# One unit's sixteen routing scatters, paced by the next unit's matmul tiles

## The chip, the cores and the metric

The kernel runs on one core of a Trainium2 chip. The metric is the device time of one execution in microseconds (us), lower is better; several executions are timed and their median is taken. The engines are TensorE (PE, with its weight loads as PEld), VectorE (DVE), ScalarE (ACT), GpSimd (POOL) and SyncE (SP), which here only issues DMAs.

## The reference, cut to what matters

The reference is one transformer block over 8 sequences of 1024 tokens, 512 features: a modulated layer norm, causal attention with 16 heads, a residual, a second modulated layer norm, and a feed-forward part made of a shared MLP and a mixture of 32 experts with 4 of them chosen for each token. Only the routing matters for the change: each token's 4 choices get a place in their expert's list, and an expert takes the first 256 of them.

```python
topk_idx, topk_w = route_tokens(scores, bias_corr)          # 4 experts per token
e_flat = topk_idx.reshape(-1)
oh = jax.nn.one_hot(e_flat, E, dtype=jnp.int32)
pos = jnp.take_along_axis(jnp.cumsum(oh, axis=0) - 1, e_flat[:, None], axis=1)[:, 0]
valid = pos < CAP                                            # CAP = 256 places
xe = jnp.zeros((E, CAP, D)).at[e_flat, pos].set(flat[tok], mode='drop')
h = relu2(jnp.einsum('ecd,ehd->ech', xe, up_w))
ye = jnp.einsum('ech,edh->ecd', h, down_w)
shared = relu2(hidden_states @ shared_up_w.T) @ shared_down_w.T
```

## The kernel before, in words

The program has four stages, one after the other: the query, key and value projections, the attention, the stage "project" (output projection, shared MLP and routing), and the experts. The change lies in the stage "project", function `project_programs`. Each engine has a program of its own there, and the programs meet only through semaphores: `wait_ge` holds an engine's queue until a count is reached, `then_inc` raises it. An engine does its queue strictly in order.

The 8192 tokens are 16 units of 512 (`UNITS`), numbered u; a unit has 4 tiles of 128 tokens (`UT`). `steps` runs `body` once for each unit, on every engine. In the body of unit u, PE does: the gate logits of u; 8 "up" tiles of the shared MLP (`UP`, each 12 matmuls of 512 columns, L2194, each raises `up_done`); the output projection of the unit u+1 in 4 tiles (`project`, 12 matmuls each, each raises `proj_done`); the 14 small matmuls that count the places in the experts' lists (`places`); and the 4 "down" tiles of u (24 matmuls each). Between and inside the down tiles stand the transposes of unit u+1's normalised rows (`turn`, L2213): the first tile's after the second down tile, the second and third tiles' after the third down tile, the fourth one's inside the last.

DVE splits the activations into a high and a low part (`a_lo`, L2150), picks the experts in eight small steps between these (`choose`), then takes the projected tiles of unit u+1 into the residual and normalises them (`attend`: L145, L147, L149 and L151 for each tile, then L2028), then closes the down tiles, and last computes the places of unit u's choices (`give_slots`, L2131 writes them into `slot` and raises `slot_done`).

POOL, in the body of unit u, does: `modulate` (L1876 and L1878: scale and shift of three of the four normalised tiles of unit u+1; each raises `h_done`, for which PE's transposes wait), `normalise` (L1887 to L1892: division of the attention output of unit u+2 and its split), and then `scatter` (L1915): 16 indirect DMAs, each of which writes 128 (token, weight) pairs to the rows of `slot_info` that `slot` names; places out of bounds are dropped. They wait for `slot_done` of unit u, and so run when PE is already in the up tiles of unit u+1.

SP waits at the start of a body for the scatters of the unit before last (`scattered`), then raises `slot_free`, which lets DVE overwrite `slot`. The unit 14 (`UNITS - 2`) differs: its first 4 scatters stand ahead of `modulate`, because PE counts its places before the projection and not behind it.

Of the kernel before, what the change touches and what calls it, by code (L numbers as in the profile page):

```python
# [23 lines left out]
UT = UNIT // P  # L24
# [12 lines left out]
def raw(ap):  # L37

    return ap.bitcast(FP32)


CREDIT = 16
# [1598 lines left out]
def project_programs(nc, x, o_dram, inv_dram, mod_dram, woT, bo, gateT, bias, upT, downT, h2_dram, info_dram, out, late, bridge, relay, e_upT, e_downT):  # L1641


    UP = HS // P
# [3 lines left out]
    with ExitStack() as ctx:  # L1648
# [62 lines left out]
        mul_done, h_done, proj_done, att_done = late.mul_done, late.h_done, late.proj_done, late.att_done  # L1711
# [3 lines left out]
        up_done, relu_done, sq_done, ahi_done, alo_done = late.up_done, late.relu_done, late.sq_done, late.ahi_done, late.alo_done  # L1715
# [3 lines left out]
        UNITS = NB * HALVES  # L1719
# [2 lines left out]
        PT = UT - 1  # L1722
        TURNS = ((), (0,), (1, 2), ())
        SCATTERED_AHEAD = TOPK
        CHOSEN_AHEAD, PLACED_AHEAD = {0: (0, 1), 1: (2,), 2: (3,), 3: (4, 5)}, 4
        DOWN_AT = {0: 0, 1: 1, 3: 2, 4: 3}
        FIRST_CHOICE = {1: (1,), 5: (2,), 7: (3, 4, 5)}
# [2 lines left out]
        def steps(eng, body):  # L1730

            for half in range(HALVES):
                body(0, half, True)
            for b in range(1, LAST):
                for half in range(HALVES):
                    body(b, half, True)
            for half in range(HALVES):
                body(LAST, half, half + 1 < HALVES)
# [118 lines left out]
        def gpsimd(pool):  # L1857
            pool.wait_ge(bridge.pv_done, CREDIT + WEIGHED)
            pool.wait_ge(bridge.o_out[0], CREDIT + 16 * GROUPS)
            pool.memset(ones[:, :], 1.0).then_inc(pool_own, 1)  # L1860
            pool.memset(before[:, :], 1.0).then_inc(pool_own, 1)
            pool.wait_ge(pool_own, CREDIT + 2)

            pool.affine_select(out=before[:, :], in_=before[:, :], compare_op=ALU.is_gt, fill=0.0, base=0,
                               pattern=[[1, P]], channel_multiplier=-1).then_inc(pool_own, 1)

            pool.iota(earlier_i[:, :, :], pattern=[[1, NGR], [-1, NGR]], base=0, channel_multiplier=0)
            pool.iota(iota_i[:, :], pattern=[[1, NE]], base=0, channel_multiplier=0)
            pool.iota(tok_i[:, :], pattern=[[P, UT]], base=0, channel_multiplier=1).then_inc(pool_own, 1)

            def modulate(b, half):
                u = b * HALVES + half
                for t in range(PT):
                    pool.wait_ge(norm_done, CREDIT + UT * u + t + 1)
                    ht = h2[:, t, :]
                    pool.tensor_tensor(ht, ht, mod[:, 1, :], ALU.mult).then_inc(mul_done, 1)  # L1876
                    pool.wait_ge(mul_done, CREDIT + PT * u + t + 1)
                    pool.tensor_tensor(ht, ht, mod[:, 2, :], ALU.add).then_inc(h_done, 1)  # L1878

            def normalise(u):  # L1880

                pool.wait_ge(o_in, CREDIT + 16 * (1 + GH) * (u + 1))
                pool.sem_inc(mark, 1)
                for g in range(NG):
                    full = o_full[g % 2]
                    own = CREDIT + 3 * NG * (u - 1) + NG + 3 * g
                    pool.tensor_tensor(full[:, :], raw(o_lo[:, g, :]), raw(o_hi[:, g, :]), ALU.mult).then_inc(o_own, 1)  # L1887
                    pool.wait_ge(o_own, own + 1)
                    pool.sem_inc(mark, 1)
                    pool.tensor_copy(o_hi[:, g, :], full[:, :]).then_inc(o_own, 1)  # L1890
                    pool.wait_ge(o_own, own + 2)
                    pool.tensor_tensor(o_lo[:, g, :], full[:, :], raw(o_hi[:, g, :]), ALU.subtract).then_inc(o_own, 1)  # L1892

            normalise(1)
            relay.scope.give_credit(pool)

            def body(b, half, more):
                u = b * HALVES + half
                if u == UNITS - 2:
                    scatter(u, half, 0, SCATTERED_AHEAD)  # L1900
                if more:
                    modulate(*((b, 1) if half == 0 else (b + 1, 0)))
                if half == 0 and not (isinstance(b, int) and b == LAST) or half == 1 and more:
                    normalise(u + 2)
                scatter(u, half, SCATTERED_AHEAD if u == UNITS - 2 else 0, UT * TOPK)
                if not more:
                    pool.wait_ge(up_done, CREDIT + UP * UNITS)
                    pool.iota(relay.iota_i[:, :], pattern=[[1, NK]], base=0, channel_multiplier=0).then_inc(relay.iota_done, 1)

            def scatter(u, half, first, end):  # L1910

                pool.wait_ge(slot_done, CREDIT + u + 1)
                pool.sem_inc(mark, 1)
                for j in range(first, end):
                    pool.indirect_dma_start(  # L1915
                        info_dram[:, :], bass.IndirectOffsetOnAxis(slot[half][:, j:j + 1].bitcast(U32), 0),
                        info[half][:, j, :], None, bounds_check=SLOTS - 1, oob_is_err=False).then_inc(scattered[half], 16)

            steps(pool, body)
            pool.wait_ge(h2_out, CREDIT + 16 * UNITS)  # L1920
            for e in range(RELAY_RING):
                relay.gather(pool, e, e, h2_dram)
            experts.gpsimd(pool)
# [384 lines left out]
def build(nc, x, cT, wmod, wqkvT, bqk, bv, woT, bo, gateT, bias, sh_upT, sh_downT, e_upT, e_downT, out):  # L2308
    mod_dram = nc.dram_tensor("mod_rows", [NB + 1, 6, D], FP32, kind="Internal").ap()
    qk_dram = nc.dram_tensor("qk_parts", [4, NB * NG, P, S], FP32, kind="Internal").ap()  # L2310
    v_dram = nc.dram_tensor("v_rows", [NB * NG, S, P], FP32, kind="Internal").ap()
    o_dram = nc.dram_tensor("o_parts", [NB * NG, P, S], FP32, kind="Internal").ap()
    inv_dram = nc.dram_tensor("inverse_totals", [NB * NG, S // UNIT, GH, UNIT], FP32, kind="Internal").ap()
    h2_dram = nc.dram_tensor("h2_rows", [T + CAP, D], FP32, kind="Internal").ap()
    info_dram = nc.dram_tensor("slot_info", [SLOTS, 2], FP32, kind="Internal").ap()
    with ExitStack() as ctx:
        relay = Relay(nc, ctx)
        late = Late(nc, ctx)
        bridge = Bridge(nc, late, ctx)
        project = project_programs(nc, x, o_dram, inv_dram, mod_dram, woT, bo, gateT, bias, sh_upT, sh_downT, h2_dram, info_dram, out, late, bridge, relay, e_upT, e_downT)  # L2320
        bridge.place(nc, ctx)

        def attention_of(before):
            return attention_programs(nc, x, qk_dram, v_dram, o_dram, inv_dram, mod_dram, woT, bo, gateT, sh_upT, bridge, before)

        run_stages(nc, x, cT, wmod, wqkvT, bqk, bv, mod_dram, qk_dram, v_dram, h2_dram, info_dram, out, bridge, attention_of, project)
# [32 lines left out]
```

## Time and profile before

| | |
|---|---|
| median of 3 timed runs | 2979.07 us (2978.61 to 2992.30) |
| the profiled execution's own time | 2963.68 us |
| its span, first to last instruction | 2961.9 us |
| mean granted TensorE clock | 0.991 of full speed |
| busy share of PE, PEld, DVE, ACT, POOL | 97%, 73%, 74%, 45%, 62% |
| stage "project" in the span | about 1700 us to 2660 us |

The profiled execution is one execution; its time is the span and 1.8 us around it, and it lies 15.4 us under the median of the timed runs. All positions in this document are us from the start of the span. A busy share is a mean over stages with different limits, so the stage "project" is read from views of its own.

### The profile page before, as it was taken

The numbers are of one execution on the slowest core, as the hardware profiler recorded it, in microseconds if no ns is written. First come the engines' busy times: TensorE is split into PE (matmuls) and PEld (weight loads), VectorE is DVE, ScalarE is ACT, GpSimd is POOL, SyncE is SP. The second block draws the span as 40 slices with busy tenths as digits, with TensorE's granted clock in tenths as the row PEclk, the third lists the DMA queues.
The fourth block names the chain that finished last, engine by engine and source line by source line (L and its number), as shares of the span: only waits on it lengthen the run. The fifth ranks groups of instructions, "written<-read, shape, count | busy, mean of one in ns | idle before, by whom it ended". The sixth has DMA issues, their size and how long they took to land. (4 is left out here: it accounts for less than half of the span.)

```text
span 2961.9 us, 49807 instructions
## 1 busy us (share of the span) xinstructions
PE 2876.0 (97%) x16480; PEld 2159.7 (73%) x16480; DVE 2185.0 (74%) x5344; ACT 1342.0 (45%) x2436; POOL 1841.5 (62%) x1077
## 2 busy tenths in 40 slices
PE   8999999999999999999999989999999999989996
PEld 5788888766666666666666578888888888878775
DVE  6555555678878878788787688888888888857764
ACT  2222222256666666666666533323332333237664
POOL 1333222268888887888878156667666766755664
PEclk9999999999999999999999999999999999999998
DMA  7555555755566556655566242233323322249996
GB/s 254 207 183 202 189 191 184 226 135 117 132 137 138 117 117 136 137 134 117 121 138 153 85 143 90 83 103 111 100 76 110 115 89 83 75 129 238 239 232 115
DMA packets 281948, 420.53 MB, mean 142 GB/s; under 512 B 48463, under 2 KB 132687, under 8 KB 281742
## 3 DMA queue, kind: packets, MB, share of 16 engines
q1 hardware_dynamic: 259214, 384.22, 45.8%
q0 software_dynamic: 22528, 33.72, 6.0%
q8 instruction: 109, 1.79, 0.3%
q14 instruction: 97, 0.79, 0.1%
HBM read 263.38 MB, written 153.01 MB: 141 GB/s over the span
## 5 line engine op out<-in xcount | busy, mean ns | idle before, releaser
L247 DVE CUSTOM_DVE_ANT_0 att_ps_s<-att_ps_s,att_causal 128x512 f32<-128x512 f32 (+1 forms) x992 | 469.5, 503 | 173.5 <-PE att_ps_s L1304 169.6
L1166 ACT ACTIVATE att_pt<-att_ps_p 128x512 f32<-128x512 f32 (+1 forms) x1024 | 524.2, 588 | 140.1 <-PE att_ps_p L1389 107.1
L1304 PE MATMUL att_ps_s<-att_ks,att_qs 96*128 96x512 f32 x1488 | 511.7, 371 | 2.2 <-DVE att_lower L253 0.6
L1386 PE MATMUL att_ps_p<-att_qs,att_ks 98*128 98x512 f32 (+3 forms) x1536 | 495.6, 363 | 8.5 <-ACT att_pt L1166 7.9
L1098 POOL TENSOR_TENSOR att_pt<-att_pt 128x1024 f32<-128x1024 f32 (+2 forms) x153 | 331.2, 2165 | 161.0 <-PE att_ps_o L1330 139.2
L1105 POOL TENSOR_TENSOR att_gathered<-att_gathered,att_pt 128x2048 f32<-128x2048 f32 (+1 forms) x92 | 388.1, 4219 | 7.2
L1915 POOL DMA_INDIRECT slot_info<-ffn_info,ffn_slot x256 | 278.8, 1089 | 110.3 <-issue 76.5
L253 DVE TENSOR_REDUCE att_lower<-att_ps_s 128x1 f32<-128x512 f32 x496 | 339.5, 684 | 5.2 <-PE att_ps_s L1304 5.2
L1386 PEld LDWEIGHTS att_ps_p<-att_qs,att_ks 98*128 98x128 f32 x1536 | 270.6, 190 | 81.0 <-issue 34.7
L1304 PEld LDWEIGHTS att_ps_s<-att_ks,att_qs 96*128 96x128 f32 x1488 | 273.4, 189 | 74.8 <-DVE att_rowmax L247 28.5
L577 POOL TENSOR_TENSOR qkv_x<-qkv_x,qkv_mod 128x512 f32<-128x512 f32 x60 | 83.5, 1392 | 368.3 <-DVE qkv_x L671 368.3
L1330 PE MATMUL att_ps_o<-att_pt,att_vs 128*32 128x512 f32 (+3 forms) x3072 | 267.6, 489 | 0.0
L2194 PE MATMUL ffn_ps_m<-ffn_dn_hi,ffn_a_hi 128*128 128x512 f32 x512 | 205.5, 401 | 3.2 <-DVE ffn_att L145 2.6
L1330 PEld LDWEIGHTS att_ps_o<-att_pt,att_vs 128*32 128x32 f32 x3072 | 90.1, 109 | 157.8 <-issue 117.0
L2194 PE MATMUL ffn_ps_m<-ffn_hT_hi,ffn_up_hi_first 128*128 128x512 f32 x512 | 201.8, 394 | 0.0
L840 PE MATMUL qkv_ps_m<-qkv_hT_hi,qkv_w_hi 128*128 128x512 f32 x512 | 200.0, 391 | 1.4 <-DVE qkv_hT_lo L676 1.4
L2194 PE MATMUL ffn_ps_m<-ffn_dn_hi,ffn_a_lo 128*128 128x512 f32 x512 | 200.2, 391 | 0.0
L2194 PE MATMUL ffn_ps_m<-ffn_dn_lo,ffn_a_hi 128*128 128x512 f32 x512 | 199.9, 390 | 0.0
L2194 PE MATMUL ffn_ps_m<-ffn_hT_lo,ffn_up_hi_first 128*128 128x512 f32 x512 | 199.7, 390 | 0.0
L2194 PE MATMUL ffn_ps_m<-ffn_hT_hi,ffn_up_lo_first 128*128 128x512 f32 x512 | 199.7, 390 | 0.0
L840 PE MATMUL qkv_ps_m<-qkv_hT_hi,qkv_w_lo 128*128 128x512 f32 x512 | 199.4, 389 | 0.0
L840 PE MATMUL qkv_ps_m<-qkv_hT_lo,qkv_w_hi 128*128 128x512 f32 x512 | 199.3, 389 | 0.0
(311 smaller groups left out, 6600.2 us busy)
## 6 DMA issues: line engine op xcount, KB each, us to landing
att_qs<-qk_parts SPq DMA_DIRECT2D x96, 512.0 KB, 6.8
att_ks<-qk_parts SPq DMA_DIRECT2D x96, 512.0 KB, 12.9
qk_parts<-qkv_out_hi SPq DMA_DIRECT2D x128, 256.0 KB, 2.2
qk_parts<-qkv_out_lo SPq DMA_DIRECT2D x128, 256.0 KB, 2.4
qkv_x<-x SPq DMA_DIRECT2D x16, 1024.0 KB, 5.5
v_rows<-qkv_out_v SPq DMA_DIRECT2D x64, 256.0 KB, 2.3
att_vs<-v_rows SPq DMA_DIRECT2D x32, 512.0 KB, 16.1
o_parts<-att_o SPq DMA_DIRECT2D x64, 256.0 KB, 7.6
```

Source lines behind the costliest of these rows:

```text
L247: dve.tensor_tensor_reduce(part, part, self.causal[:, UNIT - (c1 - c0):UNIT], scale=1.0, scalar=MASKED, op0=ALU.add, op1=ALU.max, accum_ou ...
L253: dve.reduce_max(under[:, low:low + 1], part, axis=AX.X).then_inc(self.max_done, 1)
L577: pool.tensor_tensor(xt, xt, mod[:, 1, :], ALU.mult).then_inc(mul_done, 1)
L840: last = pe.matmul(ps_m[n % BANKS][:, :], w_part[:, k, (n % NG) * P:(n % NG + 1) * P], h_part[:, k, :], start=k == 0 and a + c == 0, stop= ...
L1098: pool.tensor_tensor(into, into, tile(c)[:, :, col:UNIT], ALU.add).then_inc(add_done, 1)
L1105: pool.tensor_tensor(into, into, tile(c)[:, :, col:UNIT], ALU.add).then_inc(add_done, 1)
L1166: act.activation(tile(c)[:, h, col:UNIT], ps_p[(NPROB * prev.g + n) % NP][:, col:UNIT], ACT.Exp, scale=float(HD) ** -0.5).then_inc(exp_don ...
L1304: pe.matmul(bank("s", cur.g, i)[:, 0:c1 - c0], qs[cur.slot][0:STACK, h, t * P:(t + 1) * P], ks[cur.slot][0:STACK, h, c0:c1], start=True, s ...
L1330: last = pe.matmul(ps_o[h * HD:(h + 1) * HD, col:UNIT], vs[group.slot][:, kt, h * HD:(h + 1) * HD], tile(c)[:, h, col:UNIT], start=kt == 0 ...
L1386: last = pe.matmul(part[:, i * (UNIT - col):(i + 1) * (UNIT - col)], ks[prev.slot][:, h + i, kt * P:(kt + 1) * P], qs[prev.slot][:, h + i, ...
L1915: pool.indirect_dma_start(info_dram[:, :], bass.IndirectOffsetOnAxis(slot[half][:, j:j + 1].bitcast(U32), 0), info[half][:, j, :], None, b ...
L2194: last = pe.matmul(bank, a[m], c[n], start=i + j == 0, stop=i + 1 == len(pairs) and j == 2)
```

## The change

The 16 scatters of a unit u, for u up to 13, no longer follow each other directly. Ten of them get a wait of their own in front: scatters 2, 3, 5, 6, 8 and 9 wait for the up tiles 2 to 7 of unit u+1 (counted from 0), and scatters 11, 12, 14 and 15 for the projected tiles 0 to 3 of unit u+2, which PE computes behind those up tiles. Scatters 0, 1, 4, 7, 10 and 13 have no wait of their own and follow the one in front of them. Number, content and order of the scatters stay as they are, and units 14 and 15 keep their single run.

```diff
         SCATTERED_AHEAD = TOPK
+        BEHIND_UP = {2: 2, 3: 3, 5: 4, 6: 5, 8: 6, 9: 7}
+        BEHIND_PROJECTED = {11: 0, 12: 1, 14: 2, 15: 3}
...
                 for j in range(first, end):
+                    if u < UNITS - 2 and j in BEHIND_UP:
+                        pool.wait_ge(up_done, CREDIT + UP * (u + 1) + BEHIND_UP[j] + 1)
+                    if u < UNITS - 2 and j in BEHIND_PROJECTED:
+                        pool.wait_ge(proj_done, CREDIT + UT * (u + 2) + BEHIND_PROJECTED[j] + 1)
                     pool.indirect_dma_start(
```

## Rows read from the trace of the kernel before

**Rows 1.** Page: busy us of each engine; the ending chain's shares by engine.
```profile
PE 2876.0 (97%) x16480; PEld 2159.7 (73%) x16480; DVE 2185.0 (74%) x5344; ACT 1342.0 (45%) x2436; POOL 1841.5 (62%) x1077
DMA 6%; issue 3%; POOL 1%; ACT 0%; PE 0%; POOLq 0%; DVE 0%; DVEq 0%; ACTq 0%
```
**Rows 2.** Windows by unit: us; busy PE, PEld, DVE, ACT, POOL; clock, DMA, GB/s.
```profile
1890.10:1949.40 59.30, 59.30 (x284) 48.21 (x283) 48.72 (x104) 19.35 (x34) 40.59 (x35) 1.00 0.29 89
...
2541.60:2603.40 61.80, 59.67 (x283) 48.05 (x282) 50.91 (x113) 19.46 (x34) 43.11 (x38) 1.00 0.17 57
```
**Rows 3.** Waits of PEld, 1771.6 to 2541.6: total us, times, longest. PE's view: none.
```profile
PEld ffn_ps_g L2237 <- issue: 4.6, 13, 0.4
PEld ffn_ps_pos L2225 <- issue: 3.4, 13, 0.3
```
**Rows 4.** Timeline of PE in one unit: start, duration, line, tiles.
```profile
1901.65 0.39 PE L2194 MATMUL ffn_ps_m<-ffn_hT_hi,ffn_up_lo_first 128*128 128x512 f32 x1
...
1912.53 0.39 PE L2194 MATMUL ffn_ps_m<-ffn_hT_hi,ffn_up_lo_first 128*128 128x512 f32 x1
...
1918.65 0.39 PE L2194 MATMUL ffn_ps_m<-ffn_wo_hi,ffn_o_lo 128*128 128x512 f32 x1
...
1923.41 0.39 PE L2194 MATMUL ffn_ps_m<-ffn_wo_hi,ffn_o_lo 128*128 128x512 f32 x1
...
1940.92 1.03 PE L2213 MATMUL ffn_ps_t<-all_ident,ffn_h 128*128 128x128 f32 x8
```
**Rows 5.** Timeline of POOL in the same unit: scatters (L1915), then modulate.
```profile
1896.58 1.03 POOL L1915 DMA_INDIRECT slot_info<-ffn_info,ffn_slot  x1 [1.21 <-DVE ffn_slot L2131]
...
1899.62 0.97 POOL L1915 DMA_INDIRECT slot_info<-ffn_info,ffn_slot  x1 [0.30 <-issue]
...
1909.46 1.48 POOL L1915 DMA_INDIRECT slot_info<-ffn_info,ffn_slot  x1 [0.30 <-issue]
...
1917.66 0.97 POOL L1915 DMA_INDIRECT slot_info<-ffn_info,ffn_slot  x1 [0.30 <-issue]
1930.33 1.52 POOL L1876 TENSOR_TENSOR ffn_h<-ffn_h,ffn_mod 128x512 f32<-128x512 f32 x1 [11.70 <-DVE ffn_h L2028]
...
1938.19 1.63 POOL L1878 TENSOR_TENSOR ffn_h<-ffn_h,ffn_mod 128x512 f32<-128x512 f32 x1
```
**Rows 6.** Timelines, same unit: DVE's slot write, ACT after an up tile, SP's load.
```profile
1895.55 0.17 DVE L2131 SCALAR_TENSOR_TENSOR ffn_slot<-ffn_place,ffn_over 128x16 int32<-128x16 f32 x1
...
1899.36 0.60 ACT L1968 ACTIVATE ffn_relu<-ffn_ps_m 128x512 f32<-128x512 f32 x1 [1.08 <-PE ffn_ps_m L2194]
...
1923.83 0.37 SPq L1756 DMA_DIRECT2D ffn_o_lo<-o_parts  x1
```
**Rows 7.** Timeline around unit 14's first scatters: PE, POOL, PE.
```profile
2575.39 0.39 PE L2194 MATMUL ffn_ps_m<-ffn_wo_hi,ffn_o_lo 128*128 128x512 f32 x1
...
2571.51 1.37 POOL L1915 DMA_INDIRECT slot_info<-ffn_info,ffn_slot  x1 [1.43 <-DVE ffn_slot L2131]
2574.74 0.97 POOL L1915 DMA_INDIRECT slot_info<-ffn_info,ffn_slot  x1 [1.87 <-issue]
...
2577.29 1.14 POOL L1915 DMA_INDIRECT slot_info<-ffn_info,ffn_slot  x1 [0.30 <-issue]
2584.63 1.51 POOL L1876 TENSOR_TENSOR ffn_h<-ffn_h,ffn_mod 128x512 f32<-128x512 f32 x1 [6.20 <-DVE ffn_h L2028]
...
2587.61 0.66 PE L2213 MATMUL ffn_ps_t<-all_ident,ffn_h 128*128 128x128 f32 x4 [0.95 <-POOL ffn_h L1878]
```
**Rows 8.** DVE line 2104 over the run: duration ns min/median/max, first and last start.
```profile
L2104 DVE TENSOR_SCALAR ffn_den<-ffn_den x16: 170/437/443, 1738.1 to 2619.8; 128x4 f32<-128x4 f32 x16
```
**Rows 9.** Windows of DVE's attend in two units: columns as in rows 2.
```profile
1916.34:1927.55 11.21, 11.21 (x63) 9.12 (x63) 10.76 (x17) 0.66 (x1) 1.94 (x2) 1.00 0.23 69
2570.61:2581.84 11.23, 11.23 (x51) 9.30 (x50) 10.79 (x18) 0.00 (x0) 4.44 (x4) 1.00 0.01 0
```
**Rows 10.** Waits, 1760 to 2640: ACT on DVE; total us, times, longest.
```profile
ACT ffn_relu L1968 <- DVE ffn_a_lo L2150: 40.7, 31, 2.1
```

## The prediction, made before the changed kernel was run

> **What bounds the kernel now.** Two views come first and mislead a little. On the page PE is busy for 97% of the span and POOL for 62%, and the chain that ended last names DMA, issue and POOL [rows 1]. But the shares of that chain add up to about 10% of the span: followed back from the last instruction it covers only the expert stage and the last unit's scatters, and says nothing of the stage that is changed. So the second step is a table of windows, one for each unit of the stage "project". A unit takes 59.2 to 59.3 us, and PE is busy for all of it, at full granted clock; only unit 14's window, 61.80 us, holds about 2.1 us of PE idle [rows 2]. The third view, the waits, says the same from the other side: between 1771.6 and 2541.6 us, 13 whole units, PE has no wait at all, and its weight loads have 8.0 us of "issue" in front of the transposed logits and the place counts, which name no other engine [rows 3]. The fourth is PE's pace. From 1901.65 to 1912.53 us there are 48 matmuls of 512 columns, 10.88/48 = 0.227 us each, and through that stretch POOL issues scatters; from 1918.65 to 1923.41 us there are 21, 4.76/21 = 0.227 us each, and POOL issues none (the last one began at 1917.66) [rows 4, 5]. PE sets the stage's time, it does not wait, and the scatters do not change its pace.
>
> What the reader should look for next is how far POOL's queue is from PE. PE meets POOL through `modulate`. In the unit of the rows its first instruction starts at 1930.33 us, set free by DVE after POOL had been idle for 11.70 us; its third tile is done at 1938.19 + 1.63 = 1939.82 us, and the transposes that need it start at 1940.92 us [rows 4, 5]. So PE has 1.10 us in hand there, and POOL another 11.70 us ahead of it.
>
> **The change part by part, steady units.** Removed: nothing. Added: 10 waits in each of 14 units, 140 in all, on POOL's queue alone. What moves is the scatters.
>
> When do they now run? Up tile 2 reaches ACT at 1899.36 us, and tile 3 ends one tile, 12 x 0.227 = 2.72 us, later, at about 1902.08 us [rows 4, 6]. POOL came to scatter 2 at 1899.62 us [rows 5], so the first wait is nearly met already and every later one holds: POOL now goes at PE's pace. Projected tile 3 is complete when SP issues the load behind it, 1923.83 us [rows 6]. From a fulfilled wait to the scatter's start I take what POOL took after DVE's slot write: 1896.58 - (1895.55 + 0.17) = 0.86 us [rows 5, 6]; SP's load after the same kind of wait came within a tenth, so this is the upper of two ends. Scatter 15 then starts at about 1924.69 us and lasts 0.97 to 1.48 us, the shortest and longest of the run [rows 5], so it ends by 1925.7 to 1926.2 us in place of 1918.6.
>
> What is queued behind it? `modulate`, which cannot start before DVE's 1930.33 us. The scatters' new end is 4.1 us ahead of that, and PE has 1.10 us more. Cost to PE: 0 in each of the 14 units; the cover is POOL's idle time of 11.70 us, which shrinks to between 4 and 5 us. `normalise` stands behind `modulate` and keeps its place. Without that cover, each us by which scatter 15 were later than 5.2 us would cost 14 us in all.
>
> The other users of the scatters: SP waits for them one whole unit later (`scattered` of the unit before last), and DVE overwrites `slot` only after that. They end some 7 us later with more than 30 us in hand (a unit is 59.3 us), so neither is late. The scatters' DMAs are the same ones.
>
> Can the change win something in these units? The run of scatters does touch DVE: the tiny L2104, which reads 4 numbers a row, takes 437 ns in most units and 170 at the least [rows 8], 0.27 us more. And ACT waits 40.7 us in all for `a_lo` [rows 10], part of which is DVE being late there. But PE waits for neither [rows 3]. The bound of a gain is the 8.0 us of rows 3, 14/13 of it for 14 units: 8.6 us; nothing in the trace ties that "issue" time to the scatters, so I take 0.
>
> **Unit 13 into unit 14.** This is the one place where POOL is not far off. Unit 14's first four scatters stand between unit 13's scatter 15 and `modulate`, and PE does wait for POOL there, 0.95 us at 2587.61 us [rows 7], so a delay goes to PE in full. Projected tile 3 ends with the matmul of 2575.39 us, at 2575.78 us. Scatter 15: 2575.78 + 0.86 = 2576.64 us, ending at 2577.61 to 2578.12. After 0.30 us the four begin, at 2577.91 to 2578.42 us. Before, they took 2577.29 + 1.14 - 2571.51 = 6.92 us, with one gap of 1.87 us where the others are 0.30 [rows 7]; without it 5.35 us. They end between 2583.3 and 2585.3 us, and `modulate` starts 0.15 us later at the earliest, against 2584.63 us. The delay is 0 to 0.9 us. I take the short scatter with the gap that the rows show: 2577.91 + 6.92 + 0.15 - 2584.63 = 0.35 us.
>
> **Sum.** On the profiled execution: 2963.68 + 14 x 0 + 0.35 = 2964.0 us. The timed runs' median lies 15.4 us above that execution for a reason that no view here shows, and which the change does not touch, so the forecast for the median is 2979.07 + 0.35 = 2979.4 us.
>
> **Rivals.**
>
> *DVE's attend is slowed (slower).* The last five scatters now stand beside `attend`, whose 16 large operations on the projected tiles lead straight to `modulate`. If each lost the 0.27 us that L2104 loses, that is 4.3 us; less PE's 1.10 us, 3.2 us a unit, 14 units, 45 us: 3024 us. It decides from more than four such losses a unit (1.10/0.27). For it: L2104 shows that a scatter can hold DVE up. Against it: the trace has this very overlap. Beside unit 14's `attend` four scatters ran, and its 16 operations took 11.23 us; in an ordinary unit, with two scatters at its start, 11.21 us [rows 9]. The Trainium skill (SBUF — State Buffer, "SBUF: two separate sides") says that a DVE operation with two SBUF inputs, as two of the four per tile are, and a GpSimd operation that reads SBUF shut each other out of a shared port pair for a whole instruction; by it, attend would be the wrong neighbour for scatters and this rival likelier, but the two windows do not show such a loss. Chance 0.05.
>
> *POOL's queue is late (slower).* The wake-up or a scatter costs so much more that scatter 15 ends over 5.2 us later than worked out. The same page also says that a GpSimd DMA cannot write its descriptors while DVE runs an operation on both ports, and gives about 3.1 us for one caught so; with that figure, as an estimate, scatter 15 would end at 1927.8 us, still ahead of `modulate`. Price 14 us for each us past the point, so 1 us too much already gives 2993 us. The shortest and longest scatter speak against it. Chance 0.02.
>
> *DVE and PE are relieved (faster).* The scatters no longer crowd the choosing of experts, `a_lo` comes earlier, and the "issue" time in front of PE's small matmuls goes: at the most 8.6 us, 2970.5 us, which is 0.29% and so still inside "no change". A gain over 0.5% (14.9 us) would need PE's own pace to change. Chance that one shows: 0.05.
>
> *The change doesn't do what it says.* If the waits were met before POOL came to them, the trace would be the old one; by tile 3's 1902.08 us against POOL's arrival at 1899.62 + 0.97 + 0.30 = 1900.89 us they are not. The time would be 2979 us either way, and it counts with the forecast.
>
> **How the numbers follow.** What a measurement of this kernel can tell from no change is about 0.5%, 15 us; the three runs before spread over 13.7 us by themselves. Forecast, with the small gain and the ineffective case in it: 0.88. Slower by over 0.5%: 0.05 + 0.02 = 0.07. Faster: 0.05, which includes a median that falls near the profiled execution's time. Known costs alone would give 2970.5 to 2980.0 us; the timed runs' own spread, up to 2992.3 us, and down towards the profiled 2963.7 us, is wider than these, so the range is 2966 to 2992 us. The rivals beyond it hold less than 1 in 10.
>
> **What the next profile would show.** Right: POOL's scatters of one unit stretch over some 29 us in place of 22, in ones and twos 2.7 us apart, the last beginning just after SP's load; `modulate` still set free by DVE, with POOL idle for 4 to 5 us before it; units still 59.2 us with no PE wait; unit 14's transposes waiting for POOL by 0.3 us more. Wrong: a wait of PE for L1878 in the ordinary units, an `attend` longer than 11.2 us, or matmuls at another pace than 0.227 us.

## The result, and the profile after

| | median, us | lowest to highest | runs |
|---|---|---|---|
| before | 2979.92 | 2974.70 to 2998.47 | 11 |
| after | 2966.97 | 2961.94 to 2977.57 | 11 |

The ratio of after to before is 0.9949, with a 95% interval of 0.9929 to 0.9969: 0.51% faster. The forecast was no change.

The two profiles do not show those 13 us. On the contrary, the profiled execution of before took 2963.68 us, less than any of the eleven timed runs beside it, and that of after 2977.57 us, the slowest of its eleven. The page after, busy times and the chain that ended last:

```profile
PE 2884.5 (97%) x16480; PEld 2166.7 (73%) x16480; DVE 2180.4 (73%) x5344; ACT 1344.2 (45%) x2436; POOL 1828.4 (61%) x1077
PE 78%; DMA 5%; POOL 5%; issue 5%; DVE 5%; ACT 2%; DVEq 0%; POOLq 0%; SPq 0%; ACTq 0%
```

The busy times answer to [rows 1]; the chain now leads through PE for most of the span, where the one of before had stopped early. The timeline of POOL, in the same unit as [rows 5]:

```profile
1906.43 1.03 POOL L1921 DMA_INDIRECT slot_info<-ffn_info,ffn_slot  x1 [1.21 <-DVE ffn_slot L2137]
1907.76 1.41 POOL L1921 DMA_INDIRECT slot_info<-ffn_info,ffn_slot  x1 [0.30 <-issue]
1909.95 0.97 POOL L1921 DMA_INDIRECT slot_info<-ffn_info,ffn_slot  x1 [0.78 <-PE ffn_ps_m L2200]
1912.67 1.16 POOL L1921 DMA_INDIRECT slot_info<-ffn_info,ffn_slot  x1 [1.75 <-PE ffn_ps_m L2200]
...
1934.43 0.97 POOL L1921 DMA_INDIRECT slot_info<-ffn_info,ffn_slot  x1 [1.75 <-PE ffn_ps_m L2200]
1940.19 1.52 POOL L1878 TENSOR_TENSOR ffn_h<-ffn_h,ffn_mod 128x512 f32<-128x512 f32 x1 [4.79 <-DVE ffn_h L2034]
```

The scatters stand in ones and twos over 29 us, set free by PE's tiles, and `modulate` is still released by DVE, after 4.79 us of idle POOL. Windows of the same unit and of unit 14 (columns as in [rows 2]):

```profile
1900.03:1959.25 59.22, 59.22 (x284) 48.14 (x283) 48.43 (x103) 19.38 (x34) 39.82 (x35) 1.00 0.29 90
...
2552.40:2614.20 61.80, 59.67 (x283) 48.03 (x282) 49.68 (x110) 19.47 (x35) 42.38 (x38) 1.00 0.17 57
```

Unit 14 around its first transposes, timeline of POOL and PE:

```profile
2594.48 1.51 POOL L1878 TENSOR_TENSOR ffn_h<-ffn_h,ffn_mod 128x512 f32<-128x512 f32 x1 [0.34 <-issue]
...
2597.46 0.66 PE L2219 MATMUL ffn_ps_t<-all_ident,ffn_h 128*128 128x128 f32 x4 [0.95 <-POOL ffn_h L1880]
```

So every unit is as long as before. SP's stores of a unit's result mark the stage's pace; in the profile after, the first and the last:

```profile
1782.43 0.40 SPq L1833 DMA_DIRECT2D out<-ffn_x  x1
...
2671.10 0.39 SPq L1833 DMA_DIRECT2D out<-ffn_x  x1
```

The same two stores in the first profile of before:

```profile
1771.64 0.40 SPq L1831 DMA_DIRECT2D out<-ffn_x  x1
...
2659.65 0.39 SPq L1831 DMA_DIRECT2D out<-ffn_x  x1
```

From the one to the other 888.67 us pass in after, and 888.01 us in before. The profiled execution of after was longer mainly because it came 10.8 us later to the first of them, ahead of everything that the change touches, at a mean granted clock of 0.987 against 0.991. By the two profiles the change does nothing; by the timed runs it gains 13 us. The experiments had to find out where.

### The profile page after: what moved, and what is told of

It reads as the page before. It is cut to its first block, busy times and chain, and to the rows that moved or that the text cites. A ratio compares the mean times of both kernels' runs of the same rounds, so it can differ in the third digit from the quotient of the medians.

```text
span 2975.7 us, 49807 instructions
## 1 busy us (share of the span) xinstructions
PE 2884.5 (97%) x16480; PEld 2166.7 (73%) x16480; DVE 2180.4 (73%) x5344; ACT 1344.2 (45%) x2436; POOL 1828.4 (61%) x1077
## 4 chain that ended last, share of the span: by engine, by line
PE 78%; DMA 5%; POOL 5%; issue 5%; DVE 5%; ACT 2%; DVEq 0%; POOLq 0%; SPq 0%; ACTq 0%
PE ffn_ps_m L2200 26%; PE qkv_ps_m L840 12%; PE att_ps_o L1330 7%; PE att_ps_s L1304 7%; PE att_ps_p L1386 7%; PE qkv_ps_m L844 6%; DMA out<-exp_y,exp_tok_add 4%; PE att_ps_s L1361 2%; POOL att_gathered L1105 2%; POOL att_pt L1098 2%; DVE att_ps_s L247 2%; PE att_ps_p L1389 2%; PE exp_ps_u L1607 1%; ACT att_pt L1166 1%; PE exp_ps_y L1623 1%
## 5 line engine op out<-in xcount | busy, mean ns | idle before, releaser
L1921 POOL DMA_INDIRECT slot_info<-ffn_info,ffn_slot x256 | 269.1, 1051 | 216.9 <-PE ffn_ps_m L2200 129.1
```

The source lines that it names most:

```text
L1921: pool.indirect_dma_start(info_dram[:, :], bass.IndirectOffsetOnAxis(slot[half][:, j:j + 1].bitcast(U32), 0), info[half][:, j, :], None, b ...
```

## The experiments

The kernels of one table ran on one chip, those of each table on another, and every ratio is against the kernel before on that chip. The letters of the theories stand for what each expectation says of them.

### The kernel before and the kernel after once more, and two other placings

`null5` is the kernel before unchanged, `after5` the kernel after. `up_only` keeps the up tiles' waits alone:

```diff
-        BEHIND_PROJECTED = {11: 0, 12: 1, 14: 2, 15: 3}
+        BEHIND_PROJECTED = {}
```

`one_run_later` keeps the run of 16 whole, and starts it behind up tile 4:

```diff
-        BEHIND_UP = {2: 2, 3: 3, 5: 4, 6: 5, 8: 6, 9: 7}
-        BEHIND_PROJECTED = {11: 0, 12: 1, 14: 2, 15: 3}
+        BEHIND_UP = {0: 4}
+        BEHIND_PROJECTED = {}
```

> The kernel before, timed against itself. Theory A (the pacing of the scatters itself wins about 13 us, in the units of the stage): ratio 1.000, its runs spread as those of the kernel before, and its time sits about 13 us above the paced kernel's at the same mean granted clock. Theory B (TensorE's half-clock stretches fall differently from execution to execution, and the timed difference is made of them): the ratio can come out up to 0.4% off 1 with nothing changed, and the time of each run follows its mean granted clock, some 3 us for each 0.001 of clock, on one line for both kernels.

> The changed kernel once more. Theory A: ratio 0.995 again (0.993 to 0.997), and at equal mean granted clock its runs are some 13 us under those of the kernel before. Theory B: the ratio lies anywhere from 0.993 to 1.003, and its runs and those of the kernel before lie on one line of time against mean granted clock; only how often a low clock occurs differs.

> Only the six waits behind the up tiles; scatters 10 to 15 follow in one run. Theory A with the gain in the up tiles: ratio 0.995; with the gain at the projected tiles: 1.000. Theory B: no relation to the part that is kept, anything from 0.995 to 1.002.

> The 16 scatters of a unit stay one run, but the whole run waits for up tile 4 of the next unit, so that it begins some 8 us later and ends at about 1927 where the modulate of the same unit starts at 1930. Theory A, if the spreading wins: ratio 1.000. If the mere moving away from the end of the place computation wins: 0.995. Theory B: 0.995 to 1.002, by the clock alone. In every theory the units take 59.2 us and PE does not wait for POOL.

| | median, us | ratio | 95% interval |
|---|---|---|---|
| kernel before on this chip (17 runs) | 3017.41 | | |
| null5 | 3016.68 | 0.9991 | 0.9971 to 1.0010 |
| after5 | 2971.01 | 0.9849 | 0.9826 to 0.9871 |
| up_only | 2963.93 | 0.9827 | 0.9805 to 0.9849 |
| one_run_later | 3056.16 | 1.0143 | 1.0117 to 1.0168 |

On this chip the gain is 1.5%, three times that of the first comparison and more than either theory had for after5 and up_only, and it is not chance: the unchanged kernel repeats itself. The kernel after takes what it took before (2971 against 2967 us); it is the kernel before that is 37 us slower here. The clock does not explain it (theory B): of the executions with a mean granted clock of 0.987, after5's took 2973.74 and 2971.34 us, and those of the kernel before 3017.97 and 3020.48 us. one_run_later missed both theories, which had its ratio at 1.002 at the most and its units at 59.2 us.

The first thing to read in its new trace is the waits, 1785 to 2560 us; these four lines have no counterpart in the first profile of before, nor in after, after5 and up_only:

```profile
ACT ffn_relu L1968 <- remote: 55.0, 24, 6.2
...
PE ffn_ps_t L2213 <- POOL ffn_h L1878: 14.9, 11, 2.1
PE ffn_ps_t L2213 <- DVE ffn_hT_lo L1996: 12.0, 10, 1.2
DVE ffn_att L145 <- remote: 10.4, 6, 2.8
```

"remote" means here that the signal which ended the wait came at a time at which no instruction of the core ended. A timeline of one unit of null5 shows what that is (PE, ACT, DVE and POOL in order of time):

```profile
1908.49 1.03 POOL L1915 DMA_INDIRECT slot_info<-ffn_info,ffn_slot  x1 [1.21 <-DVE ffn_slot L2131]
...
1913.40 0.39 PE L2194 MATMUL ffn_ps_m<-ffn_hT_hi,ffn_up_lo_first 128*128 128x512 f32 x1
1913.83 0.60 ACT L1968 ACTIVATE ffn_relu<-ffn_ps_m 128x512 f32<-128x512 f32 x1 [1.08 <-PE ffn_ps_m L2194]
...
1916.55 0.60 ACT L1968 ACTIVATE ffn_relu<-ffn_ps_m 128x512 f32<-128x512 f32 x1 [1.08 <-DVE ffn_a_lo L2150]
...
1918.10 1.13 POOL L1915 DMA_INDIRECT slot_info<-ffn_info,ffn_slot  x1 [0.30 <-issue]
...
1918.84 0.39 PE L2194 MATMUL ffn_ps_m<-ffn_hT_hi,ffn_up_lo_first 128*128 128x512 f32 x1
...
1921.65 0.60 ACT L1968 ACTIVATE ffn_relu<-ffn_ps_m 128x512 f32<-128x512 f32 x1 [3.46 <-remote]
...
1922.80 0.69 DVE L2150 TENSOR_TENSOR ffn_a_lo<-ffn_relu,ffn_a_hi 128x512 fp32r<-128x512 f32 x1 [0.96 <-ACT ffn_a_hi L1956]
...
1928.55 0.69 DVE L2150 TENSOR_TENSOR ffn_a_lo<-ffn_relu,ffn_a_hi 128x512 fp32r<-128x512 f32 x1 [0.49 <-ACT ffn_a_hi L1956]
...
1930.60 0.69 DVE L145 TENSOR_TENSOR ffn_att<-ffn_ps_m,ffn_bo 128x512 f32<-128x512 f32 x1 [1.36 <-PE ffn_ps_m L2194]
...
1944.60 1.51 POOL L1876 TENSOR_TENSOR ffn_h<-ffn_h,ffn_mod 128x512 f32<-128x512 f32 x1 [13.89 <-DVE ffn_h L2028]
...
1947.59 0.66 PE L2213 MATMUL ffn_ps_t<-all_ident,ffn_h 128*128 128x128 f32 x4 [0.67 <-POOL ffn_h L1878]
```

The up tile whose last matmul ended at 1913.40 + 0.39 = 1913.79 us was taken by ACT 0.04 us later. The tile that ended at 1918.84 + 0.39 = 1919.23 us was taken at 1921.65 us, 2.42 us later, though ACT had nothing else to do: `up_done` did not arrive. The semaphore's own record stands at 1921.62 us. From there the lateness travels: ACT's relu, DVE's `a_lo`, then `attend`, which is behind `a_lo` in DVE's queue, then `modulate`, and at last PE, which waits for POOL. `attend` (1930.60 us) was held up by a late signal of its own as well: the projected tile for which it waits ended at 1927.39 us, and its record stands at 1930.48 us. The view puts this wait down to PE, because another tile ended shortly before, so the "remote" lines do not hold all of the lateness. The scatters themselves take 0.97 to 1.47 us as ever.

The run had gone on for a while by then. The tile before the late one, 8 us behind the start of the first scatter, with six scatters begun, was taken at once (1916.55 us); the late one ended 10.7 us behind it, with eight begun. In 12 of null5's 14 units the first late signal is that of a tile 10.7 to 10.9 us behind the run's start. ACT's signals were not late: in null5 DVE's `a_lo` begins at most 0.08 us after the ACT instruction it waits for has ended, or after DVE itself is free.

The semaphore records allow a count. Units 0 to 13 have 172 up and projected tiles beside or near scatters. Counted as late is a signal recorded more than 0.6 us after the end of its tile's last matmul; tiles whose signal has no record (0 to 35 of them) are left out:

| kernel | late of 172 |
|---|---|
| before, first profile | 0 |
| after, after5, up_only | 0, 0, 0 |
| null5 | 64 |
| one_run_later | 36 |

The counts are not exact. Where records are missing, a record can belong to one tile or to the next. Assigned in order, each to one tile and with the least lateness, over the up tiles of units 1 to 14 and the projected tiles of units 1 to 15, the records give 65 for null5 (2.5 us late in the mean, 8.5 us at the most) and 41 for one_run_later, and for the kernels below counts within five of those in the tables. up_only and up_only_again then have two late signals each, of unit 15's projected tiles, by 0.7 to 1.4 us; the other zeros stay zero.

one_run_later is the kernel in which the run falls on the projected tiles, for which `attend` waits directly. Its waits of DVE, same stretch:

```profile
DVE ffn_att L145 <- remote: 42.5, 14, 4.2
```

And the price fits. SP's first and last store of the stage in null5, then in after5:

```profile
1777.51 0.40 SPq L1831 DMA_DIRECT2D out<-ffn_x  x1
...
2715.66 0.39 SPq L1831 DMA_DIRECT2D out<-ffn_x  x1
```

```profile
1771.79 0.40 SPq L1833 DMA_DIRECT2D out<-ffn_x  x1
...
2660.99 0.39 SPq L1833 DMA_DIRECT2D out<-ffn_x  x1
```

They are 938.15 and 889.20 us apart: 48.95 us, where the medians differ by 3017.41 - 2971.01 = 46.4 us. Windows over the same two stretches (columns as in [rows 2]) show how PE spent them, null5 first:

```profile
1777.51:2715.66 938.15, 892.29 (x4168) 717.08 (x4166) 707.17 (x1515) 292.28 (x510) 596.80 (x508) 0.99 0.29 91
```

```profile
1771.79:2660.99 889.20, 876.75 (x4167) 711.81 (x4165) 707.36 (x1515) 290.99 (x510) 588.39 (x508) 1.00 0.31 96
```

In null5 PE is idle for 45.86 us in place of 12.45, 33.4 us more, and busy for 15.5 us more with the same work. Nearly all of the first part are waits for POOL and DVE, to which the lateness had travelled. The second part is PE running slower: the granted clock is 0.50 (1.2 GHz) for 25 us of null5's stretch and for 5.5 us of after5's, which makes some 10 us of the 15.5 (an estimate: half of the difference). Here is one such place, near 2244 us in null5: a stop of PE in the middle of a projected tile, and a window shortly behind it:

```profile
2243.75 0.59 PE L2194 MATMUL ffn_ps_m<-ffn_wo_hi,ffn_o_lo 128*128 128x512 f32 x1 [1.26 <-issue]
```

```profile
2246.20:2249.61 3.41, 3.41 (x9) 2.65 (x8) 2.67 (x4) 2.62 (x4) 0.00 (x0) 0.50 0.00 0
```

So the gain is PE's late signals that are gone, and with them PE's stops and the stretches at the lower clock. No run separates these.

### What makes the signals late

The second group asks what in the run of scatters does it. `pool_filled` keeps POOL busy without DMAs:

```diff
                 for j in range(first, end):
+                    if u < UNITS - 2 and j < UT * TOPK - KEPT:
...
+                        pool.tensor_tensor(o_full[1][:, :], o_full[0][:, :], o_full[0][:, :], ALU.mult).then_inc(pool_own, 1)
+                        continue
```

> The kernel before, with 15 of a unit's 16 scatters (units 0 to 13) left out; in their place POOL does 15 products of 128x512 elements, each some 1.4 us with its wait, so that it is as long occupied in one stretch (some 21 us) but issues one DMA with 16 landing signals in place of 16 with 256. The places of fifteen choices in these units are not stored. Theory A (what delays PE's signals is the run of landing signals): no up_done or proj_done signal more than 0.6 us late, units 59 to 60 us, ratio to the kernel before as for the changed kernel, 0.98 to 0.99 on a chip where the changed kernel gains 1.5%. Theory B (it is POOL's being occupied 22 us on end, whatever with): signals late as before, units over 61 us, ratio 0.995 to 1.005. If the products slow DVE by the port that they share, attend takes more than the 11.2 us of the kernel before, and the run can't be read for A.

`quarter_rows` keeps 16 scatters, over a quarter of the partitions:

```diff
+                    rows = P if u >= UNITS - 2 else 32
...
-                        info_dram[:, :], bass.IndirectOffsetOnAxis(slot[half][:, j:j + 1].bitcast(U32), 0),
+                        info_dram[:, :], bass.IndirectOffsetOnAxis(slot[half][0:rows, j:j + 1].bitcast(U32), 0),
```

> The kernel before, with each scatter of units 0 to 13 over 32 of its 128 partitions: a quarter of the descriptors, but 16 scatters in one run and 16 landing signals for each, as before. Three quarters of the places are not stored. Theory A (landing signals, 256 a run): signals late as before or, if a scatter becomes shorter and the run denser, more so; ratio 0.99 to 1.01. Theory C (the descriptors and their writes): less than a quarter as many late signals, units under 60.5 us, ratio 0.98 to 0.99. Under A with a run that becomes less than half as long the loss could shrink too, since fewer of PE's signals fall beside it: then the share of signals late among those that fall beside the run decides, not the time.

`eight_and_eight` has `BEHIND_UP = {8: 5}` and `runs_of_four` has `BEHIND_UP = {4: 2, 8: 4, 12: 6}`, both with no wait on projected tiles.

> The changed kernel with one pause in place of ten: scatters 0 to 7 in one run, scatters 8 to 15 in another from up tile 5's end. Theory A with a backlog that builds up: in the kernel before the first late signals came after some six to seven scatters of the run, so a few signals are late by under 3 us, at the end of each run; ratio 0.983 to 0.993. If lateness starts at once with any two scatters in a row: as many late as before, ratio 0.995 to 1.0, and then the six in a row of up_only should have been late too, which they were not.

> The changed kernel with three pauses: four scatters at once, four more behind up tiles 2, 4 and 6 each. Theory A with a backlog: no signal late by more than 0.6 us, units 59.2 us, ratio 0.98 to 0.987, as for the kernel with the up tiles' part of the change alone. If singles and pairs are needed: ratio over 0.99.

| | median, us | ratio | 95% interval | late of 172 |
|---|---|---|---|---|
| kernel before on this chip (15 runs) | 3014.24 | | | |
| pool_filled | 3095.69 | 1.027 | 1.0227 to 1.0314 | 0 |
| quarter_rows | 3097.07 | 1.0283 | 1.0234 to 1.0331 | 50 |
| eight_and_eight | 2986.44 | 0.9907 | 0.988 to 0.9934 | 31 |
| runs_of_four | 3013.53 | 0.9996 | 0.9973 to 1.0019 | 56 |

pool_filled missed as a time, for the reason that its expectation had named: the products hold up DVE. Not attend, as written there, but `a_lo`, which runs beside them:

```profile
L2159 DVE TENSOR_TENSOR ffn_a_lo<-ffn_relu,ffn_a_hi 128x512 fp32r<-128x512 f32 x93 | 90.0, 967 | 53.8 <-ACT ffn_a_hi L1965 49.4
```

One takes 967 ns where null5's take 693. The Trainium skill (SBUF — State Buffer, "SBUF: two separate sides") says that a DVE operation with two SBUF inputs and a GpSimd operation that reads SBUF shut each other out; this row agrees. Its signals can still be read: none of PE's is late beside a POOL that is busy all the time. So it is not POOL's being occupied.

quarter_rows missed too: I had 0.99 to 1.01 for landing signals and 0.98 to 0.99 for descriptors, and it became 1.028. Waits of ACT and a group of POOL:

```profile
ACT ffn_relu L1969 <- remote: 123.3, 20, 13.3
```

```profile
L1916 POOL DMA_INDIRECT slot_info<-ffn_info,ffn_slot x188 | 184.0, 979 | 70.1 <-issue 57.9 <-DVE ffn_slot L2132 12.2
```

With a quarter of the rows a scatter takes 979 ns in place of 1087 in null5, the run is denser, and a "remote" wait costs ACT 6.2 us in the mean (123.3/20) in place of 2.3 (55.0/24). So it is not the number of rows: with fewer of them it became worse. That the number of scatters in a stretch of time decides fits this, but a run that is a tenth denser and costs nearly three times as much per wait does not show it. PE itself stands still here too, without a wait that the profile shows, where null5 has two such stops of 2.3 us in all:

```profile
PE ffn_ps_m L2195 <- issue: 41.6, 41, 2.4
```

runs_of_four looks like a refutation, four in a row and no gain, until its timeline of POOL is read:

```profile
1905.81 1.14 POOL L1921 DMA_INDIRECT slot_info<-ffn_info,ffn_slot  x1 [0.30 <-issue]
1907.25 1.13 POOL L1921 DMA_INDIRECT slot_info<-ffn_info,ffn_slot  x1 [0.30 <-issue]
...
1911.25 1.14 POOL L1921 DMA_INDIRECT slot_info<-ffn_info,ffn_slot  x1 [0.30 <-issue]
1912.69 1.37 POOL L1921 DMA_INDIRECT slot_info<-ffn_info,ffn_slot  x1 [0.31 <-issue]
```

Four scatters take 5.6 us and two tiles 5.4 us, so every wait was met when POOL came to it: the fourth and fifth scatter, the eighth and ninth, stand 0.30 us apart like all others. The run is whole, and so is the loss. eight_and_eight has one real pause of some 2.4 us, about half of the late signals and about half of the gain (28 us, where up_only had 53 on its chip).

### Which DMAs do it

`one_scatter_left` leaves 15 of the 16 scatters out, with nothing in their place. `small_loads_on_sp` adds to that a run of 30 small DMAs on SP's queue in each unit:

```diff
+                        sp.wait_ge(up_done, CREDIT + UP * (u + 1) + 2)
+                        for n in range(SMALL):
+                            sp.dma_start(spare_dram[u, n, :, :], bo_sb[0:32, 0:2]).then_inc(consts, 16)
                         sp.wait_ge(proj_done, CREDIT + UT * (u + 2))
```

`before_again` is the kernel before, `up_only_again` the up tiles' part.

> The kernel before with 15 of a unit's 16 scatters (units 0 to 13) left out and nothing in their place; the places of fifteen choices in these units are not stored, so the expert stage gathers other rows and its time isn't compared. Theory A (a run of scatters delays PE's signals): no up_done or proj_done signal over 0.6 us late, units 59.2 us, ratio to the kernel before 0.98 to 0.99 if the kernel before is again near 3015 us on this chip, 0.995 to 1.0 if it is near 2965 us. If PE's signals are late for another reason: units over 61 us with them left out.

> The kernel with one scatter left, and in units 0 to 13 SP issues 30 DMAs of 32 pieces of 8 bytes each in one run from up tile 2's end, each with 16 landing signals; POOL has nothing in that stretch. With the 0.5 us that SP's issues of the loads after projection stand apart, that is some 15 us of 32 landing signals a us, against 12 a us in the run of scatters. Theory A1 (the landing signals of any DMA delay PE's): up_done and proj_done late by over 0.6 us beside the run, in a quarter or more of the 192, units over 61 us. Theory A2 (it takes DMAs that POOL makes itself, with its queue): none late, units 59.2 us, ratio as for the kernel with one scatter left.

> The kernel before unchanged, for its trace on this chip. If the lateness belongs to the run of scatters on any chip: up_done or proj_done late in some 50 to 80 of 192, units 61.5 to 63 us, span near 3015 us. If it belongs to some chips or executions alone: as in the first profile, none late, units 59.2 us, span near 2962 us.

> The changed kernel with the up tiles' waits alone, once more, as the one that could beat both kernels. Theory A: units 59.2 us, median 2960 to 2970 us whatever the kernel before takes on this chip; ratio 0.98 to 0.987 if that is near 3015 us.

| | median, us | ratio | 95% interval | late of 172 |
|---|---|---|---|---|
| kernel before on this chip (7 runs) | 3013.31 | | | |
| one_scatter_left | 2959.95 | 0.9829 | 0.9786 to 0.9872 | 0 |
| small_loads_on_sp | 3397.21 | 1.1265 | 1.1217 to 1.1313 | 0 |
| before_again (1 run) | 2999.15 | | | 60 |
| up_only_again | 2962.57 | 0.9835 | 0.9795 to 0.9876 | 0 |

one_scatter_left shows about what there is to win (its expert stage gathers other rows, so its whole time is only a guide), and up_only_again, on the same chip, comes within 2.6 us of it. The time of small_loads_on_sp says nothing on the question: the loads of the next unit queued behind the small DMAs, and PE waited for what POOL makes of them:

```profile
PE ffn_ps_m L2201 <- POOL ffn_o_lo L1897: 254.9, 9, 32.3
```

But beside those 30 DMAs no signal of PE was late. A run of small DMAs on another queue is not enough.

Three kernels more: `plain_pool_dmas` puts plain DMAs of POOL in place of 15 scatters, `fours_with_gaps` makes the pauses real, `before_third` is the kernel before.

```diff
                 for j in range(first, end):
+                    if u < UNITS - 2 and j < UT * TOPK - 1:
+                        pool.dma_start(spare_dram[u, j, :, :], info[half][:, j, :]).then_inc(scattered[half], 16)
+                        continue
```

```diff
+        BEHIND_UP = {4: 3, 8: 6}
+        BEHIND_PROJECTED = {12: 1}
```

> The kernel before with 15 of a unit's 16 scatters (units 0 to 13) replaced by plain DMAs that POOL issues, 128 pieces of 8 bytes each to rows of a spare tensor, in one run; the places of fifteen choices in these units are not stored. If any run of DMAs that POOL makes delays PE's signals: waits put down to no instruction (remote) of ACT on up tiles of 40 us or more in the profile, units over 61 us, ratio 0.995 to 1.02. If it takes the indirect kind: none, units 59.2 us, ratio as with one scatter left, 0.98 to 0.987. If the plain ones take POOL much less than 1 us each, the run is shorter and denser; then the share of signals late among those beside the run decides.

> The changed kernel with three pauses of which each is real by the times of the kernel with one run: four scatters at once (done some 8 us after the first starts), four from up tile 3's end, four from up tile 6's, four from projected tile 1's. If four in a row are too few to delay a signal: no remote waits, units 59.2 us, ratio 0.98 to 0.987. If a backlog is carried over a gap of 2 to 3 us: as with eight and eight, units 59 to 62 us, ratio 0.988 to 0.995.

> The kernel before unchanged, once more, for its trace. Late signals in some 50 to 80 of 192 and a span of 2997 to 3020 us if they belong to it on this chip; none and a span near 2962 us if an execution as in the first profile comes up.

| | median, us | ratio | 95% interval | late of 172 |
|---|---|---|---|---|
| kernel before on this chip (14 runs) | 2984.59 | | | |
| plain_pool_dmas | 2963.64 | 0.9942 | 0.9923 to 0.9961 | 0 |
| fours_with_gaps | 2967.05 | 0.9943 | 0.9921 to 0.9964 | 0 |
| before_third (1 run) | 2977.58 | | | 28 |

On this chip the kernel before is some 30 us faster than on the others, and the trace shows the same lateness, in fewer signals. Waits of before_third, and SP's two stores:

```profile
ACT ffn_relu L1968 <- remote: 11.8, 3, 6.2
DVE ffn_att L145 <- remote: 5.4, 7, 0.9
```

```profile
1771.33 0.39 SPq L1831 DMA_DIRECT2D out<-ffn_x  x1
...
2675.35 0.39 SPq L1831 DMA_DIRECT2D out<-ffn_x  x1
```

The stores of fours_with_gaps:

```profile
1772.60 0.40 SPq L1833 DMA_DIRECT2D out<-ffn_x  x1
...
2661.14 0.39 SPq L1833 DMA_DIRECT2D out<-ffn_x  x1
```

904.02 us, against 888.54 us: 15.5 us, where the medians differ by 17.5 us and the two profiled executions by 12.5 us. The ratio is that of the first comparison. The plain DMAs stood in a run too, and denser, 15 in 8 us:

```profile
1897.24 8.02 POOL L1917 DMA_DIRECT2D spare<-ffn_info  x15 [0.93 <-DVE ffn_slot L2135]
```

None of PE's signals was late beside them, on a chip where 28 were beside the scatters. So of what was tried, scatters alone do it. But the plain run is over after 8.02 us, and in null5 most first late signals came only 10.7 us behind the run's start (8.5 us at the earliest in eight_and_eight). Whether a longer run of plain DMAs would do it too was not tried. In fours_with_gaps' unit near 1900 us the first two fours were 0.78 us apart and the later pauses over 3 us; none late, but on the chip with the smallest effect, so this does not say that eight in a row are harmless: in eight_and_eight they were not.

## Why the prediction was wrong

**The step that failed** is in the sum: "The timed runs' median lies 15.4 us above that execution for a reason that no view here shows, and which the change does not touch". The first half was true and the second was not. The new traces of before, on three chips, show what such a reason can be, late signals of PE that the run of scatters makes, and that is what the change takes away: of the 15.4 us, 13 went. The profiled execution on which every row stood had none of 172 late, and lay 11 us under the fastest of eleven timed runs. I had written the warning down and filed it as noise. I also let it set the chances: 0.05 for a gain of more than 0.5%, which includes the very case, "a median that falls near the profiled execution's time", that came about (2966.97 against 2963.68 us). That the timed runs of the first comparison lost their 13 us in this way is argued, not shown, since no trace of them exists; it fits the last chip, where the trace shows it and the ratio is the same.

**"PE sets the stage's time, it does not wait"** held for the profiled execution and for the kernel after in its two profiles, and not for the kernel before in general: null5's PE waits 14.9 us for POOL and 12.0 us for DVE in that stretch, where [rows 3] had nothing. With it fell the bound of a gain, 8.6 us, which was taken from [rows 3]; the change gave 13 us in the first comparison and 46 us beside null5. Of the rivals, "DVE and PE are relieved" had the right sign and nearly the right engines, `a_lo` earlier behind ACT, but it looked for a cause in PE's small matmuls and in [rows 8], not in the signals.

**What held.** The scatters go at PE's pace, the last one begins at 1934.43 us, 0.75 us behind SP's load at 1933.68 us (forecast 0.86 us behind the tile), and POOL is idle for 4.79 us before `modulate` (forecast 4 to 5 us). A unit is 59.22 us with the same busy PE. From attend's first instruction, at 1926.19 us, to `modulate` pass 14.00 us, against 13.99 before (1916.34 to 1930.33 us in [rows 5, 9]). Neither "DVE's attend is slowed" nor "POOL's queue is late" showed: no scatter in the timeline of that unit takes longer than 1.41 us.

**Unit 14** was forecast 0.35 us worse. The four scatters do move to just before `modulate`, which now starts 0.34 us behind the last of them, but PE's wait for POOL is 0.95 us as in [rows 7] and the unit 61.80 us as in [rows 2]: the term was 0.

**The range**, 2966 to 2992 us, holds the time, for the wrong reason: its lower end came from the profiled execution, which by luck is what the kernel takes without late signals.

## What to carry to other kernels

Where the profiled execution lies outside the spread of the timed runs, the difference is a finding and not noise: take more profiles, or ask what the change does to an execution that is slower, before a cost is set to nothing. A producer's finished work is not its consumer's start: compare the end of an instruction with the start of what waits for it, above all beside long runs of small indirect DMAs. Such runs can be paced by waits on tiles that a busy engine produces anyway, and the trace must show that the waits are real, since a wait that is met on arrival (runs_of_four) changes nothing. The up tiles' part of the change is enough: 2963.93 and 2962.57 us, no slower than the whole.

## What the runs showed of the hardware

With 16 scatters in one run PE's signals to ACT and DVE arrived up to 8.5 us after the end of the matmul that sends them (null5), and in the mean of some 65 late ones 2.5 us; without such a run the median is 0.014 us. ACT's signals to DVE beside the same runs were on time. It takes several scatters in a row: in null5's unit of the timeline above the first late signal came with eight scatters begun, 1.3 to 1.6 us apart, and in up_only, with up to seven in a row on the projected tiles, none of the signals with a record was late but two of unit 15 (0.7 and 0.9 us). With fewer rows in each, ACT's wait per late signal rose from 2.3 to 6.2 us; POOL's products, SP's small DMAs and an 8 us run of plain DMAs of POOL made none late. Where the lateness is largest PE also stands still without a wait (41 times, 41.6 us, in quarter_rows). The size depends on the chip or the execution: the kernel before took 3017, 3014, 3013 and 2985 us on four chips, where the versions without late signals, other than those with added work, stayed between 2960 and 2971 us on three of them.

What stays open: by what path scatters hold up another engine's signal, why one execution of the kernel before was free of it, and how many in a row a chip bears. One rival was not tested: that the recording of signals, which loses records beside the runs, has a part in it. In the first profile of before, with no late signal, nearly all of the 4096 landing records of the scatters are there (4092); in null5 1220 are, in before_third 1366, and in after, again with no late signal in the steady units, 3172. Unit 14's last twelve scatters still stand in one run in the kernel after, and two signals of unit 15's up tiles were late there (by 4.2 and 1.6 us); pacing those too was not tried.
